# A graph-attention layer on one core: reordered engine lists, a regrouped first batch, and matmuls that alternate between two PSUM banks

## The edit

The engines' lists of a batch are reordered on the DMA queue, ScalarE and VectorE. In the first batch TensorE transposes both first x tiles ahead, and computes the first halves of wh tiles 0 and 1 before their second halves. In all other tiles the loop over the halves (c) becomes the innermost, so that neighbouring matmuls write to different banks with the same stationary operand. The number of instructions on the data is the same.

```diff
 (DMA queue, batch)
                 if after > 0:
                     turn_x(b + 1, 1)
+                load_next_x(b, 0, before)
+                load_next_x(b, 1, before)
+                if after > 1:
+                    load_next_stage(b + 2, 0, 4 * b + 5)
+                if after > 0:
+                    turn_x(b + 1, 2)
                 if before > 0:
                     store_y(b - 1, 2)
                     store_y(b - 1, 3)
-                load_next_x(b, 0, before)
-                load_next_x(b, 1, before)
                 load_next_x(b, 2, before)
                 load_next_x(b, 3, before)
-                if after > 1:
-                    load_next_stage(b + 2, 0, 4 * b + 5)
-                if after > 0:
-                    turn_x(b + 1, 2)
 
             load_stage(0, 0)
+            load_stage(0, 1)
...
                 if c == 0:
-                    load_stage(0, 1)
                     load_adj(0, 0)
                     load_adj(0, 1)
 (TensorE)
+            def wh_half(t, c, w_arrives):
+                for k in range(K):
+                    if w_arrives:
+                        pe.wait_ge(w_lo_done, K * c + k + 1)
+                    for i, (xs, ws) in enumerate(((xT_hi, w_hi), (xT_hi, w_lo), (xT_lo, w_hi))):
+                        mm = pe.matmul(pairs[:, WH_PAIR[t], cols(c)], xs[:, t % 2, k, :], ws[:, k, cols(c)],
+                                       start=(k == 0 and i == 0), stop=(k == K - 1 and i == 2))
+                return mm
+
+            def first_wh_tiles():
+
+                for c in range(C):
+                    for t in range(2):
+                        if c == 0:
+                            pe.wait_ge(xT_lo_done, t + 1)
+                        mm = wh_half(t, c, t == 0)
+                        if c == C - 1:
+                            mm.then_inc(wh_summed, 1)
 (wh_tile)
-                for c in range(C):
-                    bank = pairs[:, WH_PAIR[t], cols(c)]
-                    for k in range(K):
-                        if before == 0 and t == 0:
-                            pe.wait_ge(w_lo_done, K * c + k + 1)
-                        for i, (xs, ws) in enumerate(((xT_hi, w_hi), (xT_hi, w_lo), (xT_lo, w_hi))):
-                            mm = pe.matmul(bank, xs[:, t % 2, k, :], ws[:, k, cols(c)],
+                for k in range(K):
+                    for i, (xs, ws) in enumerate(((xT_hi, w_hi), (xT_hi, w_lo), (xT_lo, w_hi))):
+                        for c in range(C):
+                            mm = pe.matmul(pairs[:, WH_PAIR[t], cols(c)], xs[:, t % 2, k, :], ws[:, k, cols(c)],
                                            start=(k == 0 and i == 0), stop=(k == K - 1 and i == 2))
-                    if before == 0 and t == 0 and c == 0:
-                        turn_x(1)
 (agg_tile)
-                for c in range(C):
-                    bank = pairs[:, AGG_PAIR[t], cols(c)]
-                    for j in range(T):
-                        if t == 0 and c == 0:
-                            pe.wait_ge(wh_lo_done, 4 * b + j + 1)
-                        for i, wh in enumerate((wh_hi, wh_lo)):
-                            mm = pe.matmul(bank, adjT[:, t, j, :], wh[:, j, cols(c)],
+                for j in range(T):
+                    if t == 0:
+                        pe.wait_ge(wh_lo_done, 4 * b + j + 1)
+                    for i, wh in enumerate((wh_hi, wh_lo)):
+                        for c in range(C):
+                            mm = pe.matmul(pairs[:, AGG_PAIR[t], cols(c)], adjT[:, t, j, :], wh[:, j, cols(c)],
                                            start=(j == 0 and i == 0), stop=(j == T - 1 and i == 1))
 (TensorE, batch and start)
             def batch(b, s, before, after):
-                wh_tile(b, 0, before)
-                if before > 0:
+                if before > 0:
+                    wh_tile(b, 0, before)
                     for t in range(T):
                         agg_tile(b - 1, t)
-                for t in range(1, T):
-                    wh_tile(b, t, before)
+                    wh_tile(b, 1, before)
+                else:
+                    first_wh_tiles()
+                wh_tile(b, 2, before)
+                wh_tile(b, 3, before)
...
             turn_x(0)
+            turn_x(1)
 (ScalarE, batch)
-                part_planes(b, 3, before)
                 read_adj(b, s, 0, before)
                 read_adj(b, s, 1, before)
                 if before > 0:
                     raise_powers(p)
+                part_planes(b, 3, before)
                 split_x(b, 2, False)
-                if after > 0:
-                    part_planes(b + 1, 0, 1)
...
                 split_wh(b, 0, before, WH_PAIR[0])
                 if before > 0:
                     exp_v(p, 3, before - 1)
+                if after > 0:
+                    part_planes(b + 1, 0, 1)
                 keep_adj(b, s, 0, before)
                 read_adj(b, s, 2, before)
                 keep_adj(b, s, 1, before)
                 read_adj(b, s, 3, before)
-                if after > 0:
-                    part_planes(b + 1, 1, 1)
+                split_x(b, 3, False)
+                split_wh(b, 1, before, WH_PAIR[1])
                 if before > 0:
                     norm(p, 0)
                     norm(p, 1)
-                split_wh(b, 1, before, WH_PAIR[1])
-                split_x(b, 3, False)
+                if after > 0:
+                    part_planes(b + 1, 1, 1)
                 keep_adj(b, s, 2, before)
+                if after > 0:
+                    split_x(b + 1, 0, False)
+                split_wh(b, 2, before, WH_PAIR[2])
+                if after > 0:
+                    part_planes(b + 1, 2, 1)
                 if before > 0:
                     norm(p, 2)
                     norm(p, 3)
                 keep_adj(b, s, 3, before)
-                split_wh(b, 2, before, WH_PAIR[2])
-                if after > 0:
-                    split_x(b + 1, 0, False)
-                    part_planes(b + 1, 2, 1)
 (VectorE, batch)
                     score(p, 3)
+                    coefs(p, 1 - s, before - 1)
                 join(b, 2)
-                if before > 0:
-                    coefs(p, 1 - s, before - 1)
                 split_x(b, 2, False)
-                join(b, 3)
                 if before > 0:
                     scale(p, 0, before - 1, AGG_PAIR[0])
                     scale(p, 1, before - 1, AGG_PAIR[1])
                     elu(p, 0)
+                join(b, 3)
...
                     row_stats(p, 0, before - 1)
                     row_stats(p, 1, before - 1)
                     wait_for_stats(p, 1, before - 1)
-                    row_stats(p, 2, before - 1)
+                split_x(b, 3, False)
+                if before > 0:
                     row_mean(0)
                     row_mean(1)
+                split_wh(b, 1, WH_PAIR[1])
+                if before > 0:
+                    row_stats(p, 2, before - 1)
                     row_stats(p, 3, before - 1)
                     wait_for_stats(p, 3, before - 1)
-                split_wh(b, 1, WH_PAIR[1])
-                split_x(b, 3, False)
+                weigh(b, 1, before, WH_PAIR[1])
                 if before > 0:
                     row_mean(2)
                     row_mean(3)
                 if after > 0:
                     join(b + 1, 0)
-                weigh(b, 1, before, WH_PAIR[1])
                 score(b, 1)
+                if after > 0:
+                    split_x(b + 1, 0, False)
                 split_wh(b, 2, WH_PAIR[2])
-                if after > 0:
-                    split_x(b + 1, 0, False)
+                weigh(b, 2, before, WH_PAIR[2])
+                if after > 0:
                     join(b + 1, 1)
-                weigh(b, 2, before, WH_PAIR[2])
                 score(b, 2)
```

More of the change, by code:

```diff
@@ L276, in batch @@
                     turn_x(b + 1, 1)
-                if before > 0:
-                    store_y(b - 1, 2)
-                    store_y(b - 1, 3)
                 load_next_x(b, 0, before)
                 load_next_x(b, 1, before)
-                load_next_x(b, 2, before)
-                load_next_x(b, 3, before)
                 if after > 1:
@@ L287, in batch @@
                     turn_x(b + 1, 2)
+                if before > 0:
+                    store_y(b - 1, 2)
+                    store_y(b - 1, 3)
+                load_next_x(b, 2, before)
+                load_next_x(b, 3, before)
             load_stage(0, 0)
+            load_stage(0, 1)
             for c in range(C):
@@ L806, in batch @@
                     join(b + 1, 0)
-                weigh(b, 1, before, WH_PAIR[1])
                 score(b, 1)
-                split_wh(b, 2, WH_PAIR[2])
                 if after > 0:
                     split_x(b + 1, 0, False)
+                split_wh(b, 2, WH_PAIR[2])
+                weigh(b, 2, before, WH_PAIR[2])
+                if after > 0:
                     join(b + 1, 1)
```

(1 more changed line is left out.)

## The program it belongs to

```python
# x: (32, 512, 1024) f32, adj: (32, 512, 512) int32 of 0/1, W: (1, 1024, 1024), a: (1, 16, 128, 1)
Wh = matmul(h, W).reshape(B, N, 16, 64).transpose(0, 2, 1, 3)
e = leaky_relu(matmul(Wh, a[:, :, :64, :]) + matmul(Wh, a[:, :, 64:, :]), 0.2)
att = softmax(where((adj == 0)[:, None], -9e15, e), axis=-1) * adj[:, None]
h_prime = matmul(att, Wh).transpose(0, 2, 1, 3).reshape(B, N, 1024)
x = layernorm(x + elu(h_prime), axis=-1)
```

## The kernel as it stood

| | before |
|---|---|
| median of 3 (lowest to highest) | 1933.51 us (1930.76 to 1935.28) |
| the profiled execution, its span | 1934.65 us, 1932.6 us |
| TensorE matmuls busy | 1876.6 us (97%), 8210 instructions |
| VectorE busy | 1402.7 us (73%) |
| ScalarE busy | 1081.9 us (56%) |
| GpSimd busy | 496.2 us (26%) |
| mean granted TensorE clock | 0.993 of full |
| DMA | 323.34 MB, mean 167 GB/s |

### Profiler output for the unedited kernel

How to read it: one execution, slowest core, us unless ns; L and a number is a source line. 1 busy time by engine, 2 the same in 40 slices (tenths; PEclk the granted TensorE clock), 3 DMA queues, 4 the chain that set the end, 5 groups by cost and what they waited for, 6 DMA issues and landing times.

```text
span 1932.6 us, 25176 instructions
## 1 busy us (share of the span) xinstructions
PE 1876.6 (97%) x8210; PEld 1542.6 (80%) x8210; DVE 1402.7 (73%) x1745; ACT 1081.9 (56%) x1327; POOL 496.2 (26%) x715
## 2 busy tenths in 40 slices
PE   7899999999999999999999999999999999999994
PEld 6788888888888888888888888888888888888883
DVE  4667777677776787776777777777767767768775
ACT  4556655556555566555565555655555665556653
POOL 0123322133322233221233212332212332213323
PEclk9999999999999999999999999999999999999997
DMA  7666556755566655557555666655676655665532
GB/s 242 167 185 169 153 160 160 202 172 168 133 171 185 185 168 153 162 160 203 172 172 132 170 179 185 171 159 152 166 198 180 173 135 160 178 193 174 170 78 98
DMA packets 407913, 323.34 MB, mean 167 GB/s; under 512 B 340176, under 2 KB 340176, under 8 KB 407760
## 3 DMA queue, kind: packets, MB, share of 16 engines
q1 hardware_dynamic: 407888, 323.03, 60.2%
HBM read 173.02 MB, written 67.11 MB: 124 GB/s over the span
## 4 chain that ended last, share of the span: by engine, by line
DVE 24%; DMA 18%; issue 15%; ACT 13%; POOL 12%; PE 11%; SPq 5%; DVEq 1%; ACTq 0%; POOLq 0%
DMA turning<-turning 18%; PE pairs L427 8%; DVE p_sb L745 6%; DVE stats L754 5%; POOL x_sb L347 4%; DVE xT_lo L661 4%; POOL rstd L354 3%; SPq L252 3%; ACT p_sb L566 3%; ACT p_sb L568 3%; PE pairs L447 3%; ACT wh_hi L555 3%; POOL var_eps L352 3%; DVE wh_lo L676 2%; DVE x_joined L670 2%
## 5 line engine op out<-in xcount | busy, mean ns | idle before, releaser
L427 PE MATMUL pairs<-w_hi,xT_hi 128*128 128x512 f32 x2048 | 802.9, 392 | 26.7 <-DVE xT_lo L661 20.6
L427 PE MATMUL pairs<-w_lo,xT_hi 128*128 128x512 f32 x2048 | 798.9, 390 | 0.0
L427 PE MATMUL pairs<-w_hi,xT_lo 128*128 128x512 f32 x2048 | 798.6, 390 | 0.0
L347 POOL TENSOR_TENSOR x_sb<-p_sb,x_sb 128x1024 f32<-128x1024 f32 x128 | 308.0, 2406 | 1048.8 <-DVE p_sb L745 1048.8
L427 PEld LDWEIGHTS pairs<-w_hi,xT_hi 128*128 128x128 f32 x2048 | 385.7, 188 | 118.9 <-DVE xT_lo L661 36.4
L427 PEld LDWEIGHTS pairs<-w_hi,xT_lo 128*128 128x128 f32 x2048 | 385.7, 188 | 80.7
L427 PEld LDWEIGHTS pairs<-w_lo,xT_hi 128*128 128x128 f32 x2048 | 385.9, 188 | 79.4
L527 ACT ACTIVATE turning<-x_stage 128x2048 uint16<-128x2048 uint16 x126 | 240.2, 1906 | 363.2 <-DMA turning<-turning 363.2
L447 PE MATMUL pairs<-wh_hi,adjT 128*128 128x512 f32 x1024 | 399.6, 390 | 3.7 <-DVE prod L683 3.5
L447 PE MATMUL pairs<-wh_lo,adjT 128*128 128x512 f32 x1024 | 399.1, 390 | 0.0
L676 DVE TENSOR_TENSOR wh_lo<-pairs,wh_hi 128x1024 fp32r<-128x1024 f32 x128 | 156.1, 1219 | 227.3 <-ACT wh_hi L555 227.3
(11 more groups left out here) (54 smaller groups left out, 983.8 us busy)
## 6 DMA issues: line engine op xcount, KB each, us to landing
x_stage<-in_x SPq DMA_DIRECT2D x128, 512.0 KB, 3.7
x_sb<-in_x SPq DMA_DIRECT2D x128, 512.0 KB, 6.0
out<-x_sb SPq DMA_DIRECT2D x128, 512.0 KB, 2.7
adj_int<-in_adj SPq DMA_DIRECT2D x128, 256.0 KB, 3.3
v_sb<-in_W SPq DMA_DIRECT2D x8, 256.0 KB, 6.7
x_sb<-in_W SPq DMA_DIRECT2D x8, 256.0 KB, 7.3
adjT_b<-adj_b SPq DMA_TRANSPOSE x128, 3.6
turning<-turning SPq DMA_TRANSPOSE x126, 5.0
```

Source lines behind the costliest of these rows:

```text
L347: pool.tensor_tensor(x_sb[:, t, :], p_sb[:, t % 2, :], x_sb[:, t, :], ALU.add).then_inc(res_done, 1)
L427: mm = pe.matmul(bank, xs[:, t % 2, k, :], ws[:, k, cols(c)], start=(k == 0 and i == 0), stop=(k == K - 1 and i == 2))
```

## Measured

Change in run time: -1.7%.

The change took 1901.63 us (median of 4, 1900.69 to 1903.20), the kernel before 1934.39 us beside it (median of 4, 1930.76 to 1938.58). The ratio is 0.9831, with a 95% interval of 0.9809 to 0.9853. The profiled execution took 1900.69 us with a span of 1898.6 us, 34.0 us less than the 1932.6 us of before.

A forecast was written before the change was run, and what follows sets the result against it. The prediction took TensorE, busy 97% of the span, as the bound: 1933.5 - 25 (steady batches) - 4 (start) = 1904.5, plus 2.5 us for new small waits, gave 1907 us. The range was 1896 to 1924.

The forecast's parts named there:

- 25 us in the steady batches: TensorE's steady batches: reordered lists remove one bubble per batch, 31 x 0.8 = 25 us saved.
- 4 us at the start: First batch on TensorE: tile 1's first half hides the second w_lo wait, about 5 us; 4 us counted.
- nothing for the alternating banks: TensorE's matmuls: alternating banks gives nothing, as the aggregation already switches every eight matmuls at the same 0.227 us each.
- 2.5 us for new small waits: Tightly interleaved lists: 2.5 us added for new small waits, since transposing DMAs and part_planes also move.
- The bound: TensorE sets the time: busy 97% of the span, against VectorE's 73% and ScalarE's 56%.
- 31 times 0.8 us: Steady batches: a 0.8 us bubble in each, from a 58.86 us period against 58.0 us of matmuls; 25 us.
- the cause of the bubble: Tile 3's first matmul waits for xT_lo because split_x(b, 3) stands late in both lists; moving it some 7 us earlier cures it.
- the second wait for the weights: TensorE at the start: second of two w_lo waits (6.0 us together), hidden by tile 1's first half, about 5 us.
- The forecast's evidence: Aggregation on TensorE: the bank already changes every eight matmuls, and eight take 1.81 us, the same 0.227 each.
- The 5 ns per matmul: Slower case, chance 0.08: strictly alternating banks costs TensorE 5 ns on each of 8192 matmuls, 41 us, giving 1948 us.

## Afterwards

### Why the prediction was right on the time, and where its reasons failed

The forecast was 1907 us, with 1896 to 1924 as the range; the change took 1901.63 us. It summed 25 us in the steady batches, 4 us at the start, nothing for the alternating banks, and took back 2.5 us for new small waits. The two traces are 34.0 us apart: 25.1 us in the steady batches, 7.4 us at the start and 1.4 us at the end. The last is no more than scatter, as the same change without the alternating banks had an end 2.5 us longer (38.55 against 36.03 us).

The bound was right. TensorE lost one small bubble per batch: the batch that the forecast read took 58.86 us where 256 matmuls need 58.03. After the change the batch takes 58.03 us, and between the first matmuls of the first and of the last aggregation 25.1 us are gone (1816.74 to 1791.61 us). That 31 times 0.8 us met this so closely is in part luck: the trace lists 26 waits in the steady batches, not 31, and they cost nearer 1 us each (25.1 / 26).

The step that failed is the cause of the bubble. The forecast put it on the place of split_x(b, 3) in the lists, behind statistics, norms and split_wh(b, 1), and on the lists that move it ahead. With split_x(b, 3) moved ahead alone, the kernel took 1925.18 us, 7.5 us less and not 25: TensorE then waited for scale of the batch before. With join(b, 3) moved out of the way as well it took 1928.62 us and waited ahead of the next batch's tile 0; with split_wh(b, 2) and split_x(b + 1, 0) taken out from behind the norms too, 1923.40 us, and the wait was ahead of tile 3 again. Each move handed the wait on to another tile.

The main cause, shown by a run: in the kernel before, ScalarE and VectorE both come to an item that waits for the same DMA transpose, 6.45 and 5.19 us in the batch read: part_planes(b + 1, 0), which prepares the next batch's first x tile for its transpose, and join(b, 3), which puts tile 3 of this batch together once that transpose has landed. Behind these two stand scale of the batch before, which multiplies the finished aggregation by its coefficients, and exp_v, which takes the exponential of that. So exp, the residual, the statistics and the norms all run late, and the splits that TensorE needs stand behind them. With only these two items moved behind that work, and every split where it was, the kernel took 1911.13 us against 1933.16, a ratio of 0.9881 (0.9865 to 0.9898): the whole 25.1 us of the steady batches, less about 2 us at start and end. Moving join(b, 3) alone is not enough: the time was 1938.13 us against 1933.28, as exp_v still stood behind part_planes, which waited 7.08 us. No run moved part_planes alone; in the trace of the kernel before, exp_v waits another 0.66 us for scale after part_planes is done, so that its first exp would have come no earlier there. The forecast named part_planes and the transposing DMAs only as a source of new waits, and in the steady batches none came: the 2.5 us taken back for them were one part of the miss. The Trainium skill's page "Trainium Architecture — The Big Picture", section "Inside one NeuronCore", says that each engine has its own instruction stream and meets the others only through semaphores; the trace agrees, as VectorE and ScalarE stood idle for 5.19 and 6.45 us and did not pass over the item that waited.

The start was mis-sized, 7.4 us instead of 4, and put on the wrong item. The forecast expected the regrouped first batch to bring it, by hiding the second wait for the weights. That regrouping alone took 1932.08 us against 1932.64, ratio 1.0003 (0.9994 to 1.0013): the wait went to xT_lo ahead of tiles 2 and 3 of that batch. The lists alone took 1903.52 us, and in their trace the wait of 4.9 us ahead of tile 3 is gone, and with it the matmuls at half the clock behind it; the first aggregation starts at 72.08 us instead of 78.40, 6.3 of the 7.4 us. With the regrouping on top of the lists it starts at 70.44 us, but the times do not separate the two (ratios 0.9843 and 0.9846).

The alternating banks gave nothing, as forecast. Without them the change took 1902.07 us against 1901.63 with them, and alone they gave a ratio of 1.0002 (0.9993 to 1.0012). The forecast's evidence held: one switch in eight had cost and saved nothing, and one at every matmul did the same, 0.227 us each. The 5 ns per matmul that the forecast named as the way to a slower time did not appear.

Open is which of the other list moves carry the gain at the start. It is nearly all of the 7.6 us between the kernel with the two moves (1911.13 us, first aggregation at 79.44 us) and the lists alone (1903.52 us, first aggregation at 72.08 us); no run took them apart. Nor did a run put the two items back into the whole change: the two moves are shown to be enough for the steady batches, not to be the only way.

### What to carry to other kernels

When an engine's hand-written list is late by a little in every round, look not at the item that the bound engine waited for but upstream for the first item on which an engine sits waiting for a DMA while ready work stands behind it. Here, moving the late item itself handed the wait to another one three times, and a gain at the start of a pipeline reaches the end only if the next input is not set by something else. Idle times of 5 to 6 us on engines that are 73% and 56% busy were worth 0.8 us per batch on the one that was 97% busy.

### What the runs showed of the hardware

A 128x512 matmul of this kernel (f32 operands in fp32r) starts 0.2267 us after the one before at the full clock (granted clock 1.00 from 60 to 1850 us after the change) and 0.427 us at half of it (55.52, 55.94, 56.37, 56.80 us in the kernel before, granted clock 0.50), with weights loaded for each matmul in 0.19 us. The Trainium skill's page "TensorE: Matmul & The Clock Gate", section "Wait — 56ns, not 53.3ns?", gives 426.7 ns cold and 215.7 ns warm for 512 columns. The trace agrees on the first and not on the second, where the measured 226.7 ns stands, 11 ns more for each of 8192 matmuls; neither the bank nor a stationary operand used twice in a row changes it.

TensorE came back from its waits in different ways. In the kernel before, after 4.90 us of idle time ahead of tile 3 of the first batch, the next matmuls came 0.43 us apart for about 3 us, which is the 1.2 GHz level; the granted clock from 55.5 to 58.0 us is 0.50:

```profile
54.92 0.80 PE L427 MATMUL pairs<-w_hi,xT_hi 128*128 128x512 f32 x1 [4.90 <-DVE xT_lo L661]
55.52 0.63 PE L427 MATMUL pairs<-w_lo,xT_hi 128*128 128x512 f32 x1
```

After the change the wait there was 2.45 us, and the matmuls kept the pace of 2.4 GHz, with a granted clock of 1.00 from 49 to 52 us:

```profile
49.07 0.73 PE L443 MATMUL pairs<-w_hi,xT_hi 128*128 128x512 f32 x2 [2.45 <-DVE xT_lo L679]
49.63 0.62 PE L443 MATMUL pairs<-w_lo,xT_hi 128*128 128x512 f32 x2
```

So with the shorter wait some 1.4 us of slow matmuls behind it were gone as well (seven of them, 0.2 us each). Whether the length of the wait did it is open: no run varied the wait alone, and with split_x(b, 3) and join(b, 3) moved a wait of 2.98 us at the same place was followed by a granted clock of 0.50.
